# Edge placing with running counts as two bf16 parts, in a four-layer graph network on one core

**Profiler page.** How to read it: one execution, slowest core, us unless ns; L and a number is a source line. 1 busy time by engine, 2 the same in 40 slices (tenths; PEclk the granted TensorE clock), 3 DMA queues, 4 the chain that set the end, 5 groups by cost and what they waited for, 6 DMA issues and landing times. The chain is left out here.

```text
span 10345.8 us, 57617 instructions
## 1 busy us (share of the span) xinstructions
PE 2096.0 (20%) x14986; PEld 1864.8 (18%) x14986; DVE 5933.5 (57%) x9635; ACT 2898.2 (28%) x2905; POOL 6833.7 (66%) x7186
## 2 busy tenths in 40 slices
PE   2655555552000000000900005400004000020002
PEld 1655555551000000000700004300003000010002
DVE  7877655553555525555778886588875322332225
ACT  0333233331333303332245552255531000110002
POOL 0777767776777667776277773477762777667774
PEclk9999965555555555555955557755555555555556
DMA  0811011111333313333456664466651333223331
GB/s 9 276 29 28 20 46 34 32 32 33 111 112 112 101 47 112 112 112 116 150 195 213 212 212 142 157 214 214 214 181 43 105 105 106 93 87 105 104 105 61
DMA packets 489704, 1161.68 MB, mean 112 GB/s; under 512 B 183120, under 2 KB 278562, under 8 KB 431266
## 3 DMA queue, kind: packets, MB, share of 16 engines
q0 software_dynamic: 255936, 474.70, 16.3%
q1 hardware_dynamic: 203490, 628.76, 16.2%
q10 hardware_dynamic: 29952, 54.54, 1.9%
HBM read 669.62 MB, written 487.85 MB: 112 GB/s over the span
## 5 line engine op out<-in xcount | busy, mean ns | idle before, releaser
L875 POOL DMA_INDIRECT slots<-REC,plc_idx x1664 | 1597.8, 960 | 554.6 <-issue 505.6
L979 POOL DMA_INDIRECT l_swp_G<-table,KVI x1664 | 1573.1, 945 | 529.3 <-issue 517.9
L1285 POOL DMA_INDIRECT l2s_G<-table,OTHI x832 | 785.2, 944 | 427.1 <-issue 253.0
L1285 POOL DMA_INDIRECT l3s_G<-table,OTHI x832 | 786.6, 945 | 301.6 <-issue 253.2
L979 POOL DMA_INDIRECT l0i_swp_G<-table,OTHI x832 | 785.1, 944 | 297.0 <-issue 253.2
L979 POOL DMA_INDIRECT l0o_swp_G<-table,OTHI x832 | 785.1, 944 | 274.6 <-issue 253.2
L746 PEld LDWEIGHTS plc_pr<-plc_seen,plc_otf 128*128 128x128 f32 x3328 | 847.0, 324 | 21.3 <-issue 12.2
L746 PE MATMUL plc_pr<-plc_seen,plc_otf 128*128 128x49 f32 x3328 | 848.4, 410 | 11.1 <-DVE plc_seen L661 11.0
L1092 DVE SCALAR_TENSOR_TENSOR l_swp_QS<-l_swp_QS,KEEP,l_swp_QX 128x128 f32<-128x128 f32 x1664 | 589.6, 354 | 36.3 <-DMA l_swp_QX<-queries 8.9
L1151 DVE TENSOR_TENSOR_SCAN l_swp_X<-l_swp_AW,l_swp_X 128x2244 f32<-128x2244 f32 x104 | 501.5, 4822 | 0.1
L677 DVE TENSOR_SCALAR plc_idx<-plc_pos 128x8 uint32<-128x8 f32 x208 | 36.1, 174 | 724.8 <-DMA slots<-REC,plc_idx 723.6
(11 more groups left out here) (536 smaller groups left out, 10094.5 us busy)
## 6 DMA issues: line engine op xcount, KB each, us to landing
sums<-l_swp_ROW SPq DMA_DIRECT2D x104, 1088.0 KB
l_swp_QX<-queries SPq DMA_DIRECT2D x104, 1024.0 KB, 7.8
sums<-l0i_swp_ROW SPq DMA_DIRECT2D x52, 1088.0 KB
sums<-l0o_swp_ROW SPq DMA_DIRECT2D x52, 1088.0 KB
queries<-plc_zrow SPq DMA_DIRECT2D x33, 1664.0 KB
sums<-l3s_ROW SPq DMA_DIRECT2D x52, 1032.0 KB, 4.4
plc_low<-low_rows ACTq DMA_DIRECT2D x208, 256.0 KB, 3.2
sums<-l2s_ROW SPq DMA_DIRECT2D x52, 1024.0 KB, 4.4
```

Source lines behind the costliest of these rows:

```text
L875: pool.indirect_dma_start(out=slots, out_offset=bass.IndirectOffsetOnAxis(ap=idx[:, c % IB, j:j + 1], axis=0), in_=g.REC[:, c * CH + j, :] ...
L979: pool.indirect_dma_start(out=G[:, c % GR, j, :], out_offset=None, in_=table, in_offset=bass.IndirectOffsetOnAxis(ap=index[:, c * CK + j:c ...
L1285: pool.indirect_dma_start(out=G[:, c % GR, j, :], out_offset=None, in_=table, in_offset=bass.IndirectOffsetOnAxis(ap=g.OTHI[:, k, c * CK + ...
```

**Old kernel.**

| what | before |
|---|---|
| median of 3 runs (lowest, highest) | 10347.43 us (10347.37, 10347.53) |
| the profiled execution's own time | 10347.56 us |
| its span in the trace | 10345.8 us |
| mean granted TensorE clock | 0.596 |
| PE, PEld busy | 2096.0 us (20%), 1864.8 us (18%) |
| DVE busy | 5933.5 us (57%) |
| ACT busy | 2898.2 us (28%) |
| POOL busy | 6833.7 us (66%) |

**Task.**

```python
edge_index = jnp.stack([src, dst])
x = _layernorm(x + _L0_gnn_ref(x, edge_index, ...))       # attention in both directions
x = _layernorm(x + _L1_gnn_ref(x, ..., edge_index, edge_type_4))  # typed attention, two layers
x = _layernorm(x + _L2_gnn_ref(x, edge_index, ...))       # normalised sum over neighbours
x = _layernorm(x + _L3_gnn_ref(x, edge_index, edge_weight1, ...))
```

**Change tried.** The fp32 tile `otf` is gone. `otb` has four buffers and serves both products. ScalarE rounds `seen` to bf16 (`most`), VectorE subtracts that from `seen` and stores the rest in bf16 (`rest`). The fp32 product is replaced by two bf16 products, with `most` and with `rest`, into the same sum.

```diff
--- before.py
+++ after.py
@@ -501,8 +501,8 @@
 
 
     with Space(nc, tag) as s:
-        hot, apart, low_b, low_f, equal, kept, tally = (s.sem(x) for x in (
-            "hot", "apart", "low_b", "low_f", "equal", "kept", "tally"))
+        hot, apart, low_b, rounded, rested, equal, kept, tally = (s.sem(x) for x in (
+            "hot", "apart", "low_b", "rounded", "rested", "equal", "kept", "tally"))
         row_ok = [s.sem(f"row_ok{b}") for b in range(LB)]
         carried, seen_ok, found = s.sem("carried"), s.sem("seen_ok"), s.sem("found")
         picked, ranked, index_ok = s.sem("picked"), s.sem("ranked"), s.sem("index_ok")
@@ -511,8 +511,9 @@
         olo = s.sb("olo", [P, 2, CH, P], BF16)
         ohi = s.sb("ohi", [P, HB, CH, NB], BF16)
         low = s.sb("low", [P, LB, CH, P], BF16)
-        otb = s.sb("otb", [P, 2, CH, P], BF16)
-        otf = s.sb("otf", [P, FB, CH, P])
+        otb = s.sb("otb", [P, FB, CH, P], BF16)
+        most = s.sb("most", [P, 2, CH, NB], BF16)
+        rest = s.sb("rest", [P, 2, CH, NB], BF16)
         bm = s.sb("bm", [P, 2, CH, P], BF16)
         seq = s.sb("seq", [P, 2, NB, CH + 1])
         seen = s.sb("seen", [P, 2, NB, CH + 1])
@@ -663,6 +664,15 @@
                                      seq[:, b, :, :].rearrange("p h j -> p (h j)"), 0.0,
                                      ALU.mult, ALU.add).then_inc(seen_ok, 1)
 
+            def take_rest(c):
+
+                b = c % 2
+                v.wait_ge(rounded, c + 1)
+                if c >= 2:
+                    v.wait_ge(found, c - 1)
+                v.tensor_tensor(rest[:, b, :, :].rearrange("p j h -> p h j"), seen[:, b, :, 0:CH],
+                                most[:, b, :, :].rearrange("p j h -> p h j"), ALU.subtract).then_inc(rested, 1)
+
             def finish(c):
 
                 b = c % 2
@@ -711,6 +721,8 @@
                         link(v.tensor_copy(g.CNT[:, count, :], pc[:, 0:NB]))
                     if c == NCH - 2:
                         offsets(v, link, g, count, pc[:, NB:2 * NB], pc[:, 2 * NB:3 * NB], summed, tot[:, :], end[:, :], has[:, :])
+                if 0 <= c + 1 < NCH:
+                    take_rest(c + 1)
                 if 0 <= c < NCH:
                     finish(c)
                 if project is not None and 0 <= c - TAB0 < TABLE_PARTS:
@@ -732,19 +744,19 @@
                 if c >= 1:
                     pe.wait_ge(kept, c)
                 for j in range(CH):
-                    last = pe.matmul(pe_q[:, j, :], otb[:, c % 2, j, :], otb[:, c % 2, j, :], start=True, stop=True)
+                    last = pe.matmul(pe_q[:, j, :], otb[:, c % FB, j, :], otb[:, c % FB, j, :], start=True, stop=True)
                 last.then_inc(equal, 1)
 
             def find(c):
                 b = c % 2
-                pe.wait_ge(low_f, c + 1)
+                pe.wait_ge(low_b, c + 1)
                 pe.wait_ge(kept, c + 1)
-                pe.wait_ge(seen_ok, c + 2)
+                pe.wait_ge(rested, c + 1)
                 if c >= 2:
                     pe.wait_ge(picked, c - 1)
                 for j in range(CH):
-                    pe.matmul(pr[:, b, j * NB:(j + 1) * NB], otf[:, c % FB, j, :], seen[:, b, :, j],
-                              start=True, stop=False)
+                    pe.matmul(pr[:, b, j * NB:(j + 1) * NB], otb[:, c % FB, j, :], most[:, b, j, :], start=True, stop=False)
+                    pe.matmul(pr[:, b, j * NB:(j + 1) * NB], otb[:, c % FB, j, :], rest[:, b, j, :], start=False, stop=False)
                     last = pe.matmul(pr[:, b, j * NB:(j + 1) * NB], bm[:, b, j, :], ohi[:, c % HB, j, :],
                                      start=False, stop=True)
                 last.then_inc(found, 1)
@@ -833,17 +845,20 @@
                               ).then_inc(row_ok[c % LB], 16)
 
             def turned_digits(c):
-                f = otf[:, c % FB, :, :]
+                o = otb[:, c % FB, :, :]
                 act.wait_ge(row_ok[c % LB], 16 * (c // LB + 1))
                 if c >= FB:
                     act.wait_ge(found, c - FB + 1)
-                act.activation(f, low[:, c % LB, :, :], ACT.Square, bias=g.minus[:, 0:1]).then_inc(apart, 1)
+                act.activation(o, low[:, c % LB, :, :], ACT.Square, bias=g.minus[:, 0:1]).then_inc(apart, 1)
                 act.wait_ge(apart, c + 1)
+                act.activation(o, o, ACT.Relu, bias=1.0, scale=-1.0).then_inc(low_b, 1)
+
+            def round_counts(c):
+                b = c % 2
+                act.wait_ge(seen_ok, c + 2)
                 if c >= 2:
-                    act.wait_ge(equal, c - 1)
-                act.activation(otb[:, c % 2, :, :], f, ACT.Relu, bias=1.0, scale=-1.0).then_inc(low_b, 1)
-                act.wait_ge(low_b, c + 1)
-                act.activation(f, f, ACT.Relu, bias=1.0, scale=-1.0).then_inc(low_f, 1)
+                    act.wait_ge(found, c - 1)
+                act.activation(most[:, b, :, :].rearrange("p j h -> p h j"), seen[:, b, :, 0:CH], ACT.Copy).then_inc(rounded, 1)
 
             for c in range(LB - 1):
                 load_row(c)
@@ -852,6 +867,8 @@
                     if c + LB + 2 < NCH:
                         load_row(c + LB + 2)
                     turned_digits(c + 3)
+                if 0 <= c + 1 < NCH:
+                    round_counts(c + 1)
                 if project is not None and c >= 0 and c // 2 < NB:
                     n = c // 2
                     if c % 2 == 0:
```

**Estimate beforehand.** The prediction took GpSimd's scatter issue, about 10.1 us a chunk and untouched by the change, to bound both placings. It added 0 to 2 us for the starts to 10347.4, giving 10348.5 us, range 10338 to 10360.

**Outcome.** The edit cost 1.6% of the run time.

| what | before | after |
|---|---|---|
| median (runs) | 10347.49 us (8) | 10516.92 us (8) |
| ratio, 95% interval | | 1.0163 (1.0152 to 1.0174) |
| the profiled execution's own time, span | 10347.56, 10345.8 us | 10516.87, 10515.2 us |
| mean granted TensorE clock | 0.596 | 0.770 |

The kernel is 169.4 us slower, 1.6%. The forecast was 10348.5 us, no change.

What follows compares the result with a forecast made beforehand.

Steps and rivals of the forecast that it cites:

- GpSimd sets the pace, 10.1 us a chunk: In both placings, GpSimd's eight scatters a chunk, each 0.958 us plus a 0.30 us gap, take about 10.1 us.
- the fp32 products are not the limit: From 400 to 1200 us, TensorE's largest item, yet TensorE also stood idle 4.2 us a chunk.
- the subtraction costs what a copy of that size costs, 0.56 us: VectorE's added subtraction over 392 elements, priced from a copy of that size at 559 ns: 0.56 us a chunk.
- ScalarE's activation, forecast as a short one: In each chunk, ScalarE loses one 1.06 us activation and gains a short one, given no size.
- it lies within VectorE's 2.7 us of waiting a chunk: The added 0.56 us a chunk fits VectorE's 2.7 us wait for older scatters, also in the second placing.
- a busier VectorE doesn't lengthen a scatter: In the placings, scatters keep their length, since late in the first one took 0.95 us with VectorE silent.
- the term that it put at nothing: In both placings, nothing of the change was to touch GpSimd's 10.1 us a chunk.
- the starts cost 0 to 2 us: At each placing's start two subtractions precede the first indices, twice 1.1 us; shorter products give back at most about that.
- The way to slower that I named: In the recurrence, VectorE's wait is no slack: 208 x 0.56, about 116 us, giving 10464 us; slower by over 0.2%: 0.05.

**Why the prediction was wrong.**

**The main cause.** The change gives VectorE a subtraction whose two inputs both lie in SBUF. While it runs, a scatter that GpSimd starts stands still. One scatter in eight grew from 0.96 to between 1.1 and 2.2 us, together 158.6 of the 169.4 us, and GpSimd's scatters set the pace of both placings. The subtraction added alone to the kernel before cost 144 us (10493.4 against 10349.0 us). The same slow subtraction with one input from PSUM left scatters at 0.96 us and the kernel at 10355.9 us.

The kernel before had shown it already. Its longest scatter, the 2327 ns of the view of the scatters, started inside a table operation in the second placing that reads two columns of `plc_tab_rec`, both in SBUF:

```profile
1403.45 1.67 DVE L424 SCALAR_TENSOR_TENSOR KVI<-plc_tab_rec 128x832 uint32<-128x832 f32 x1
...
1403.77 2.33 POOL L875 DMA_INDIRECT slots<-REC,plc_idx  x1 [0.30 <-issue]
```

**How long the stall is.** Overlap runs from the scatter's start to the subtraction's end. In the runs with an in-order write, overlaps of 0.27, 0.44, 0.58 and 0.79 us gave stalls of 0.14, 0.31, 0.48 and 0.67 us: all of it less 0.1 to 0.13. In the full change, with the transposed write, 0.97, 1.35, 1.60 and 1.85 us gave 0.33, 0.71, 0.97 and 1.20: all of it less about 0.64. Overlaps up to about 0.11 us cost nothing. Both rise one for one, so it is a block and no slowing down; that the transposed write is let go some 0.5 us before its recorded end is a reading of these numbers and not tested. The Trainium skill, "SBUF — State Buffer", section "Who interferes with whom", states that a VectorE instruction with two SBUF inputs contends with a GpSimd instruction that reads SBUF, and one with at most one such input (outside two-port modes) doesn't. The pair of 10493.4 and 10355.9 us agrees. The same section of the Trainium skill infers that such a two-input operation doesn't hold up the making of DMA descriptors. Here one did hold up the issue of an indirect scatter, which took 1.71 in place of 0.96 us, and the measurement decides. Whether the scatter's read of its indices from SBUF waits or the writing of its descriptors, no run here separates.

Point by point:

- That GpSimd sets the pace, 10.1 us a chunk: right. It does so after as well, at 10.1 plus the stall: the long scatter of the chunk at 1001.30 us and the next one are 10.82 us apart.
- That the fp32 products are not the limit: right. TensorE lost 574 us of work (2096.0 to 1521.9) and nothing came of it. ScalarE and TensorE aren't to blame for the loss either, by the run with the subtraction alone.
- That the subtraction costs what a copy of that size costs, 0.56 us: wrong in size. It took 1.98 us. The copy wrote SBUF in order and read in transposed order only from PSUM; the subtraction reads one SBUF input and writes its SBUF result with a step of 98 bytes. With the read alone transposed it took 1.05 us, with the write transposed and the other input from PSUM 1.97 us, with neither transposed 0.56 us. The same page of the Trainium skill, "SBUF — State Buffer", section "Door 1: The DMA port swizzle", says that SBUF has 16-byte lines and that each access that crosses to a new line pays a penalty; these durations fit that. ScalarE's activation, forecast as a short one, took 2.02 us for the same reason of order (0.53 us in order), and VectorE stood only 34.5 us for it in all.
- That it lies within VectorE's 2.7 us of waiting a chunk: right in itself. VectorE still waited 1.4 us a chunk with 1.98 us more to do.
- That a busier VectorE doesn't lengthen a scatter, since one took 0.95 us with VectorE silent: this is the step that failed. That row beside the median of 958 ns shows that VectorE's usual operations did no harm. It says nothing of a new kind. All the large VectorE operations of an ordinary chunk before take at least one input from PSUM, or have only one: the comparisons (`fixed`), the scan (`fixed`), the mask (`pe_q`), the hits (`pr`). The subtraction of `seen` and `most` is the first one with both in SBUF that runs in every chunk, and the names in the rows of the page show it. The exceptions before were the table operations of a few chunks of the second placing: four with two SBUF inputs came with scatters of 2.33, 2.12 and twice about 1.53 us. The row with the maximum of 2327 ns was the sign that the forecast passed over; the stalled scatters of the new subtraction are the term that it put at nothing, and they cost 158.6 us. In its length the transposed order counts: with both parts in order the full change took 10356.7 us, ratio 1.0008 (0.9998 to 1.0017), that is no difference beyond the interval.
- That the starts cost 0 to 2 us: too small. They cost 4.6 and 5.1 us, since two subtractions of 1.98 us stand before the first indices, not of 0.56.
- The way to slower that I named was 10464 us, by VectorE's wait being no slack. The time went that way and past it, but by another mechanism: VectorE kept its slack, and it was GpSimd that lost time.

**What to carry to other kernels.**

Before a VectorE operation is called free because VectorE has slack, look where its inputs lie: with both in SBUF it blocks an indirect DMA that GpSimd starts inside it for nearly as long as it covers it, and where GpSimd sets the pace that goes straight into the time. Put one input in PSUM, or keep the operation short and away from a scatter's start; an order that seems harmless may be so only by phase (10356.7 against 10369.9 us for one step of difference). Take the cost of a strided operation from a row with the same strides in the same memory, not from one of the same size. And read the maximum of a group beside its median: what made the one long scatter may be what the change repeats in every chunk.

**What the runs showed of the hardware that was not expected.**

- A step of 98 bytes between 2-byte elements cost ScalarE the same as VectorE: the rounding of 392 elements took 2.02 us transposed and 0.53 us in order. ScalarE's slow write, unlike VectorE's two-input subtraction, left scatters alone: 150 that it covered without the subtraction had a median of 0.958 us, and the longest took 0.98 us.
- Who starts first matters: a scatter that had started 0.07 us before the subtraction took 0.96 us, one that started 0.15 us after it took 1.24 us. It doesn't hold for every operation: in the kernel before, a scatter that had started 0.52 us before a cast from fp32 to uint32 within SBUF (0.92 us) took 1.56 us.
- Two SBUF inputs are not the only case. In the kernel before, a gather of GpSimd that started 0.08 us into a one-input operation from SBUF to SBUF took 1.35 in place of 0.94 us, while a `RECIPROCAL` that covered others by over 1 us left them at 0.94 us. Which one-input operations stall it was not tested.

```profile
6306.77 0.63 DVE L1759 TENSOR_SCALAR t_SQ<-t_SQ 128x896 f32<-128x896 f32 x1
...
6306.85 1.35 POOL L1557 DMA_INDIRECT t_NV<-sums,LASTI  x1 [0.30 <-issue]
```

- The granted TensorE clock was 1.00 at first in both traces. In the kernel before it fell at 1378 us, with TensorE busy 585.4 of the 1020 us from 280 to 1300 us, and was then mostly 0.50 (1.2 in place of 2.4 GHz), with 1.00 again from 4928 to 5180 us, where TensorE was busy. In the trace after it stayed at 1.00 until 5349 us, with TensorE busy 278.1 us in that same stretch. But this differs between executions of one kernel: of ten of the kernel after, four had a mean of 0.77 and six of 0.60, while the kernel before had 0.594 to 0.596 in all 27 executions whose clock is on record. What decides it wasn't tested. It was worth nothing here: from the last scatter's start to the end both traces take the same, 7869.0 us before and 7868.6 us after, and the executions after at 0.60 took 10511.9 to 10520.0 us, those at 0.77 took 10516.9 to 10520.1 us.
